# First attention: its event order searched with 200 partial orders kept at each step, in place of 40

### What does this kernel compute?

```python
# layer 0: causal attention with 16 heads of 8 dimensions, beside a ternary feed-forward network
scores = jnp.einsum('bthd,bshd->bhts', q, k * softmax_scale) + causal_mask     # 2048 x 2048, 16 heads
attention = jax.nn.softmax(scores, axis=-1)
context = jnp.einsum('bhts,bshd->bthd', attention, v)
x = x + context.reshape(B, S, E) @ Wout + bout + ffn(xn)    # ffn: 128 -> 512, relu squared, 512 -> 128
# layer 1: a linear attention, and a causal softmax attention with 8 experts behind it
```

### What was edited?

One number in the arguments of the first attention's plan, the width of its search:

```diff
--- before.py
+++ after.py
@@ -792,7 +792,7 @@
              {("q", 3): 0, ("k", 3): 3000, ("k", 2): 9000, ("k", 1): 15000, "gap": 21000, ("k", 0): 27000,
               ("q", 2): 35000, ("q", 1): 45000, ("q", 0): 55000, "fc": 8000, "pr": 16000},
              network=[unit for n in ORDER
-                      for unit in (*[("up", n, g) for g in range(F0 // P)], *[("down", n, i) for i in range(TC)])], search=(40, 700, 1.0))
+                      for unit in (*[("up", n, g) for g in range(F0 // P)], *[("down", n, i) for i in range(TC)])], search=(200, 700, 1.0))
```

### Where does the old version spend its time?

The page is one execution under the profiler, slowest core; times in us unless marked ns, Lnnn a source line. Parts: engine busy times, 40 slices in busy tenths (PEclk is TensorE's granted clock), DMA queues, the critical chain, the costliest instruction groups (busy, mean ns, idle before and its releaser), DMA issues. The chain is left out here.

```text
span 656.2 us, 13153 instructions; the slowest of 8 cores (645.1 to 656.2 us)
## 1 busy us (share of the span) xinstructions
PE 574.5 (88%) x4978; PEld 272.1 (41%) x4978; DVE 496.1 (76%) x1072; ACT 425.1 (65%) x973; POOL 122.6 (19%) x167
## 2 busy tenths in 40 slices
PE   2678869999999999999999999995796478988598
PEld 1432424332524533233333343441665025665497
DVE  4877758999899789989778888867495589861344
ACT  2522539999699599999998988873044025646242
POOL 3693210120220201011001111235143100000000
PEclk9876659999999999999999999996597559997599
DMA  5899740000000000000000300000149801141000
GB/s 129 208 249 178 145 129 1 1 2 1 2 1 1 3 1 1 2 2 1 2 2 1 131 1 2 3 2 0 48 103 222 168 1 53 57 143 44 1 1 9
DMA packets 36775, 33.71 MB, mean 51 GB/s; under 512 B 7236, under 2 KB 34900, under 8 KB 36452
## 3 DMA queue, kind: packets, MB, share of 16 engines
q1 hardware_dynamic: 32520, 25.52, 17.2%
q10 hardware_dynamic: 4192, 7.34, 3.6%
HBM read 21.96 MB, written 10.75 MB: 50 GB/s over the span
## 5 line engine op out<-in xcount | busy, mean ns | idle before, releaser
L1090 ACT ACTIVATE a_probs<-psum 128x512 f32<-128x512 f32 (+8 forms) x768 | 330.9, 535 | 93.1 <-PE psum L1025 52.1
L1176 DVE TENSOR_REDUCE a_part_max<-psum 128x1 f32<-128x512 f32 (+4 forms) x504 | 325.6, 701 | 52.4 <-PE psum L970 31.2
L960 PE MATMUL psum<-ks,queries 48*128 48x512 bf16 (+3 forms) x676 | 179.6, 377 | 22.4 <-issue 8.4
L1019 PE MATMUL psum<-queries,ks 50*128 50x512 bf16 (+16 forms) x896 | 181.8, 322 | 10.9 <-DMA queries<-a_max_rows 9.3
L1041 PE MATMUL psum<-a_probs,values 128*9 128x512 f32 (+15 forms) x1792 | 171.0, 469 | 8.4 <-POOL a_probs L1130 5.6
L1019 PEld LDWEIGHTS psum<-queries,ks 50*128 50x128 bf16 x896 | 60.1, 95 | 118.2 <-ACT a_probs L1090 77.2
L960 PEld LDWEIGHTS psum<-ks,queries 48*128 48x128 bf16 x676 | 48.5, 95 | 113.9 <-DVE a_part_max L1176 77.5
L1130 POOL TENSOR_SCALAR_AFFINE_SELECT a_probs<-a_probs 128x512 f32<-128x512 f32 x64 | 40.8, 638 | 220.4 <-ACT a_probs L1090 220.4
L1041 PEld LDWEIGHTS psum<-a_probs,values 128*9 128x9 f32 x1792 | 29.7, 89 | 50.0 <-issue 32.2
L970 PE MATMUL psum<-future,rows 64*128 64x128 bf16 (+2 forms) x384 | 47.5, 225 | 0.0
L1173 DVE CUSTOM_DVE_ANT_0 xn<-psum,xn 128x512 f32<-128x512 f32 x60 | 38.5, 687 | 6.1 <-PE psum L960 5.7
(11 more groups left out here) (212 smaller groups left out, 546.4 us busy)
## 6 DMA issues: line engine op xcount, KB each, us to landing
ks<-parts SPq DMA_DIRECT2D x16, 384.0 KB, 7.7
parts<-a_probs SPq DMA_DIRECT2D x8, 384.0 KB, 7.2
queries<-parts SPq DMA_DIRECT2D x8, 384.0 KB, 6.3
parts<-a_probs SPq DMA_DIRECT2D x8, 256.0 KB, 7.3
queries<-in_tables ACTq DMA_DIRECT2D x1, 2048.0 KB, 9.5
parts<-parts SPq DMA_DIRECT2D x4, 384.0 KB, 4.5
gates<-in_wg ACTq DMA_DIRECT2D x1, 1536.0 KB, 6.8
ups<-in_wu ACTq DMA_DIRECT2D x1, 1536.0 KB, 8.6
```

The lines of the kernel that those rows point to most:

```text
L960: ins = pe.matmul(ps[:, bank + b, m * w:(m + 1) * w], qs[rows(half, False), cq, 2 * j + pr, i * P:(i + 1) * P], ks[rows(half, False), 2 * ...
L1019: ins = pe.matmul(bank[:, m, skip:W], ks[rows(half, True), 2 * j + pr, t * P:(t + 1) * P], qs[rows(half, True), cq, 2 * j + pr, skip:W], s ...
L1090: act.activation(probs[:, k % RING, half, prs[0]:prs[-1] + 1, skip:W], ps[:, bank_of(b), :].rearrange("p (h q) -> p h q", h=HB)[:, :, skip:W],
L1176: dve.tensor_reduce(part_max[live, b, :, kc].rearrange("p (h m i) -> p h m i", h=2, m=2)[:, halves[0]:halves[-1] + 1, prs[0]:prs[-1] + 1, ...
```

### How long did it take before?

| | before |
|---|---|
| time, median of 3 runs (lowest to highest) | 660.82 us (654.96 to 663.98) |
| time of the profiled execution | 658.3 us |
| its span, slowest core (all cores) | 656.2 us (645.1 to 656.2) |
| TensorE busy | 574.5 us, 88% |
| VectorE busy | 496.1 us, 76% |
| ScalarE busy | 425.1 us, 65% |
| GpSimd busy | 122.6 us, 19% |

### What happened to the run time?

Faster: a run takes 0.57% less time than it did.

The changed kernel takes 655.52 us in the median (653.86 at the lowest) against 660.22 us for the kernel before, measured beside it in 20 runs each. A core group of the chip sometimes runs at a lower clock for a whole run, and such runs are left out of the ratio: it is 0.9943, with a 95% interval of 0.9928 to 0.9959. The change makes the kernel 0.57% faster, about 3.8 us (2.7 to 4.8), far within 2%, but clear of the noise.

A forecast was written before the change was run, and what follows sets the result against it. TensorE was taken to bound the stretch from 160 to 400 us (busy 238.21 of 240 us). The terms gave 660.8 - 2 - 1 = 658 us; the prediction was 658.5 us, between 648 and 668.

The forecast's parts named there:

- The larger term: Beginning and end of the stage: a tenth of 18.2 us of listed waits goes, about 2 us.
- the smaller one: Between 160 and 400 us: fewer changes between kinds of matmul bring at most another 1 us.
- the dense stretch: From 160 to 400 us: TensorE bounds it, busy 238.21 of 240 us, with 1.8 us of open idle time.
- badly packed matmuls: TensorE matmuls following each other badly, time lost that a busy share hides; removable by reordering, as is idle time.
- the open waits at both ends: Ring start and first job's maxima transfer; last products waiting for GpSimd's clearing: about 2 of 18.2 us goes.
- five listed waits: Named waits listed for the whole stage, 5.6 + 4.9 + 3.1 + 2.3 + 2.3 = 18.2 us, at its beginning and end.
- The strongest way to the other side: Whole stage: tighter order leaves less slack, late transfers and clearings double waits, TensorE's clock falls; 675 us; slower by over 2%: 0.07.

### Why was the prediction right, and where it was wrong?

**The time and its direction: right, and the size nearly, by luck.** 658.5 us were forecast, within 648 to 668 us, with 0.84 on less than 2% of change; the kernel took 655.52 us. The forecast gain was 2.3 us against 660.8 us (its two terms, 2 and 1 us, give 657.8 us, and why 658.5 was taken is not said), the measured one is 3.8 us (2.7 to 4.8). The larger term did not come and the smaller one came out three times as large.

**That TensorE bounds the dense stretch, and the change can only remove idle time or badly packed matmuls: right.** TensorE is busy for 238.21 of 240 us from 160 to 400 us before and for 238.33 after, and the middle of the attention, from the first job's context copy (ScalarE) to the last job's copy of maximum rows (VectorE), became 3.3 us shorter all the same (3.2 on core 7). On that core nearly as many matmuls, 2,682 before and 2,680 after, took 300.13 us of busy time before and 297.22 after, and idle time fell by only 0.25 us. The gain is in what TensorE's full busy row hides.

**The step that failed: where the gain lies.** The prediction took 2 us from the open waits at both ends, and gave the dense stretch at most 1 us, through fewer changes between kinds of matmul. The runs showed the opposite. The middle went from 302.2 to 298.9 us: 3.3 us, not 1. The changes of kind in the order went only from 386 to 382, 0.4 us at the 100 ns that the search counts for each, so they are not the cause. Of core 7's 3.2 us about 1 us is the network's, with 18.2 us of the middle before and 17.2 after, and 1.8 us is that the matmuls that form scores (1,348 before, 1,354 after) lie closer together: overlaps counted once, they cover 157.8 us before and 155.9 after, at a granted clock of 1.00 in both. At the far end the tail, from that last copy of maximum rows to the last context copy, grew from 21.4 to 21.9 or 22.3 us, and TensorE's five listed waits grew from 18.2 to 22.5 us. At the near end the two orders are the same for their first 151 events; the stretch from the first copy of maximum rows to the first context copy took 51.1 us in the mean of the cores before and 49.9 after, but three other kernels with the old order there took 49.7, 50.3 and 50.6 us, so no gain of the change is shown in it.

**The main cause.** The wider search found another order for the steps between the 151st and the 600th of its 1,451, and the gain comes with them: with the changed order's first 600 steps and a narrow search behind them the ratio was 0.9915 (0.9883 to 0.9948), with the old first 600 steps and a wide search behind them 1.003. What differs most in this part is the feed-forward network. The kernel before has all 32 network products among its first 600 steps and the changed one 20; from 137 to 220 us TensorE spent 17.6 us on them before and 4.6 us after, and ScalarE was busy for 80.5 of 83 us in place of 74.2, with 21 more full-width exponentials. With the network held back by a rule (its 21st and later products not before 240 units of row maxima) and still 40 orders kept, the kernel took 0.9923 (0.9895 to 0.9952) of the time before, and the stretch from the first to the last context copy, with 2,771 matmuls of TensorE in both, took 319.5 us in place of 323.6: the whole gain without the wider search.

That a later network is the cause by itself is not shown, and one run speaks against it. With 50 orders kept, 9 of the 32 products lie behind step 600, TensorE spends 6.9 us on them from 137 to 220 us and ScalarE makes 117 full-width exponentials there, nearly as in the changed kernel; yet its middle took 306.0 to 307.2 us and the kernel 1.0067 (1.0031 to 1.0104) of the time before; falls of the granted clock in its middle account for a part of that, by an estimate from another run 1.4 us on the three fastest cores, and leave 2.4 to 2.8. So it matters how the order as a whole fits, and the modelled end, which had 378.8, 374.2 and 384.4 us for 40, 200 and 50 orders kept, told better and worse apart on the chip; the count of late products did not. One way in which late products help is seen: in the changed kernel 15 of the network's matmuls (1.9 us), and with the rule 24 (3.5 to 4.4 us), lie in the tail, where TensorE was busy for only 13.04 of 21.40 us before. The rest is only argued: early in the attention a chunk's queries have the most keys, and exponentials and maxima can keep ScalarE and VectorE supplied for as long as TensorE makes scores for them; the network's products give those engines 290 to 640 ns per matmul of TensorE with little to do.

**Why less arrived than the search found.** By the search's own clock the new order ends 4.7 us earlier: 1.1 us of that lie ahead of the first context copy, 2.9 in the middle and 0.7 in the tail. On the chip the middle gave 3.3 us, and what lies ahead of the first context copy is within the differences between cores. The shortfall is the tail, which grew by 0.8 us in the mean of the cores in place of falling by 0.7; so from the first to the last context copy the chip kept 2.5 us of the modelled 3.6. In the tail GpSimd's clearing of diagonal tiles waits in line behind the next layer's roots, which wait for VectorE's statistics. These norms are placed after the search and are not in its costs. The new order has 18 score matmuls left behind the transpose of the last maxima, where the old one has 25, and TensorE waits for 8.2 us in one piece ahead of the last job's first cleared product. With the norms moved behind the attention in both kernels, the tails were 13.4 to 14.8 us (old order) and mostly 13.0 to 13.2 us (new order), and the lead from the first to the last context copy was 4.9 us. These runs moved all of the norms' work, and the granted clock in the tail rose with it: with the old order it was 0.65 to 0.67 before the move and 0.72 to 0.87 after it, with the new order 0.67 to 0.77 and 0.87 to 1.00. So the share of the line on GpSimd alone is not measured. The Trainium skill's page "TensorE: Matmul & The Clock Gate", section "Step-by-step: what each phase is for", says that TensorE is the only engine that reorders; GpSimd's rows agree, with its clearing at 451.29 us behind roots that it did not need.

**The strongest way to the other side, an order so tight that late transfers and clearings double the waits (675 us): did not happen,** but its mechanism is the one of the tail. The tail grew by only 0.5 to 0.9 us, because the order before has the same norms in the same place and loses nearly as much: 21.4 us where the search counts 12.6. Nor did the clock fall: between the last two landmarks 0.67 was granted before and 0.68 after (core 7).

**What "wider" is worth.** The prediction took a wider search for one that finds at least as tight an order. Width 50 finds an order whose modelled end is 5.5 us later than that of width 40, and the chip took 1.0067 (1.0031 to 1.0104) of the time. Orders are kept by a rank in the middle of the way, and the best at that point need not lead to the best end: this is how the program is written, and no run tests it further.

### What carries over to other kernels?

When one engine is 99% busy on both sides of a change, compare landmarks (the same copy of the same job) instead of busy shares. In the kernels before and after, a stretch with few transfers repeated within 0.2 us on eight cores, so that a gain of 0.5% stood out in one trace. Look at every core and at its granted clock, as in other orders a fall of the clock on some cores made 1.4 us or more of difference there, and count the instructions between the landmarks, as work moved across one of them looks like a gain: with the network held back, the middle was 5.0 us shorter and the whole stretch only 4.1. A host-side search that is asked for a better order is judged by its modelled end and not by its width or by one feature of the order. And everything that shares an in-order engine with the critical path belongs in the schedule: with steps put in afterwards, partly on an engine that is 19% busy, this stage's tail was 7 to 9 us longer than without them.

### What did the runs show of the hardware?

- The attention's middle, with some 2,700 matmuls of TensorE at full clock, takes 302.22 to 302.27 us on eight cores, and 302.21 to 302.24 us on six cores of another kernel with the same order there (302.5 and 303.8 on the other two). Where cores of one kernel differ by more, the granted clock fell on the slower ones: with the old first 600 events and a wide search behind them four cores at 1.00 took 303.3 us and four with one fall to the lower level 304.6 or 304.7; with the network held back two cores at 1.00 took 295.8 and five with one fall 297.1 to 297.3. The stretch with many transfers varies by microseconds (50.1 to 54.1 us).
- The same matmuls can take different busy time at full clock: 2,682 in the middle took 300.13 us in the kernel before (core 7) and 301.40 us with the old first 600 events and a wide search behind them (core 4), both at a granted clock of 1.00.
- A fully busy row of TensorE says little of its pace: 238.21 and 238.33 us of 240 in two orders of which one gets through nearly the same work 3.3 us earlier. The Trainium skill's first page, "Trainium Kernel Development and Optimization", section "Performance Expectations", warns that matmul busy time tells little of the distance to the limit, as matmuls are pipelined; this trace agrees.
- The granted clock is low in the tail, 0.66 from 440 to 460 us before and 0.59 after, where TensorE was busy for only 11.70 and 9.32 of 20 us. With network products left in the tail by the rule, the clock there was 0.85 to 1.00, with TensorE busy for 14.1 to 15.7 of 22 us on seven cores.
